# One expert's first 128 rows selected on TensorE instead of being read back from HBM, and the row loads moved to one queue

**Profiler page.** The page is one execution under the profiler, slowest core; times in us unless marked ns, Lnnn a source line. Parts: engine busy times, 40 slices in busy tenths (PEclk is TensorE's granted clock), DMA queues, the critical chain, the costliest instruction groups (busy, mean ns, idle before and its releaser), DMA issues. The chain is left out here.

```text
span 139.3 us, 3892 instructions
## 1 busy us (share of the span) xinstructions
PE 127.8 (92%) x1208; PEld 112.6 (81%) x1208; DVE 104.3 (75%) x416; ACT 73.5 (53%) x215; POOL 60.0 (43%) x98
## 2 busy tenths in 40 slices
PE   6899899999889999688999899999999999999970
PEld 6844799689639899567881889999999999999960
DVE  1469999989998877777582157888888889988580
ACT  5533415653367551665600026888787886986100
POOL 8900000011300034775778220476868777690150
PEclk9999999999999999999955559999999999999997
DMA  4999399999995008811121389897988751015405
GB/s 119 259 451 419 161 403 407 409 335 282 295 279 167 5 6 317 297 52 58 41 63 57 83 213 337 248 326 203 362 271 267 219 166 42 25 38 177 167 0 153
DMA packets 16423, 28.47 MB, mean 204 GB/s; under 512 B 1793, under 2 KB 9878, under 8 KB 16276
## 3 DMA queue, kind: packets, MB, share of 16 engines
q1 hardware_dynamic: 13700, 25.43, 55.4%
q0 software_dynamic: 1152, 2.07, 4.4%
q10 hardware_dynamic: 1552, 0.73, 2.1%
HBM read 19.55 MB, written 12.09 MB: 227 GB/s over the span
## 5 line engine op out<-in xcount | busy, mean ns | idle before, releaser
L1493 PE MATMUL ps<-w_all,hid 128*128 (+1 forms) x184 | 24.6, 277 | 0.0
L1493 PEld LDWEIGHTS ps<-w_all,hid 128*128 128x128 f32 x184 | 22.4, 192 | 0.6 <-issue 0.2
L507 POOL DMA_INDIRECT back<-kTm,xg x16 | 15.9, 996 | 14.0 <-ACT kTm L710 7.6
L1179 PE MATMUL ps<-zeros 128*128 128x128 f32 x118 | 19.1, 311 | 0.6 <-POOL SQ L494 0.6
L701 ACT ACTIVATE hid<-ps,D 128x128 f32<-128x128 f32 x48 | 13.6, 362 | 11.3 <-PE ps L1478 11.1
L1179 PEld LDWEIGHTS ps<-zeros 128*128 128x128 f32 x118 | 17.1, 221 | 2.7 <-POOL SQ L494 2.2
L464 POOL DMA_INDIRECT rows<-x2k,row_at x16 | 16.1, 1007 | 6.6 <-issue 3.6
L472 POOL TENSOR_TENSOR h<-h,tab 128x512 f32<-128x512 f32 x2 | 2.5, 1266 | 28.4 <-DVE tab L923 23.6
L1478 PE MATMUL ps<-xgT,D 128*128 128x128 f32 x96 | 13.6, 288 | 0.2 <-DVE xgT L1081 0.2
L1478 PEld LDWEIGHTS ps<-xgT,D 128*128 128x128 f32 x96 | 12.5, 203 | 0.6 <-DVE xgT L1081 0.6
L701 ACT ACTIVATE hid<-ps,last_parts 128x128 f32<-128x128 f32 x44 | 12.4, 362 | 0.0
(11 more groups left out here) (235 smaller groups left out, 279.4 us busy)
## 6 DMA issues: line engine op xcount, KB each, us to landing
rows<-blank SPq DMA_DIRECT2D x8, 589.5 KB, 6.7
D<-pack SPq DMA_DIRECT2D x12, 386.0 KB, 5.7
last_parts<-pack SPq DMA_DIRECT2D x11, 386.0 KB, 3.4
pack<-w1b SPq DMA_DIRECT2D x1, 2064.0 KB, 16.2
w_all<-w SPq DMA_DIRECT2D x1, 2048.0 KB, 12.1
back<-zeros SPq DMA_DIRECT2D x1, 1152.0 KB, 9.1
xg<-rows SPq DMA_DIRECT2D x16, 65.5 KB, 3.5
xT_oT<-patches SPq DMA_DIRECT2D x2, 512.0 KB, 5.9
```

Of the source, the lines that this page charges most:

```text
L507: nc.gpsimd.indirect_dma_start(back, bass.IndirectOffsetOnAxis(ap=xg[j][:, P:P + 1].bitcast(U32), axis=0), z[j], None, bounds_check=P * K ...
L1179: mm(ps[:, bank, 0:P], zeros[:, :], zeros[:, :], start=True, stop=True)
L1493: last = mm(ps[:, 6 + j % 2, 0:P], hid[j % 2][:, f, :], w2_all[:, bass.ds(expert_j, 1), f, :].rearrange("p a n -> p (a n)"), start=(f == 0 ...
```

**Starting point.**

| | before |
|---|---|
| time, median of 3 | 140.62 us |
| profiled execution, its own time | 141.1 us |
| its span | 139.3 us |
| TensorE busy | 127.8 us (92%) |
| VectorE busy | 104.3 us (75%) |
| ScalarE busy | 73.5 us (53%) |
| GpSimd busy | 60.0 us (43%) |
| mean granted clock of TensorE | 0.946 |

**Reference program.**

```python
xf = x.reshape(-1, D)                                  # D = 128
logits = xf @ router_w                                 # 8 experts
gate_vals, idx = jax.lax.top_k(logits, K)              # K = 2
gates = jax.nn.softmax(gate_vals, axis=-1)
for e in range(E):
    h = jax.nn.relu(xf @ w1[e] + b1[e]) @ w2[e] + b2[e]    # 128 -> 512 -> 128
    y = _layernorm(xf + h, gamma[e], beta[e])
    w = jnp.sum(jnp.where(idx == e, gates, 0.0), axis=-1)
    out = out + w[:, None] * y
```

**Modification.** The fixed slots now hold experts 1, 2, 0, 3, 4, so slot 0 is expert 1. For slot 0, VectorE multiplies the expert's column of choices with the ranks, which gives each token its place in the table, and compares it with the 128 row numbers; that makes a matrix of zeros and ones per tile. TensorE multiplies the nine tiles of normalised tokens by these matrices and so has slot 0's rows already turned, without HBM. Slot 0's two products are put around the beta products, ahead of the loop, which starts with slot 1. The count of zero products ahead of the loop falls from 8 to 2. All row loads are asked for by the SP queue (before: slots 0 to 6 by ScalarE's queue), in the order 2, 0, 1, 3, 4, 5 and so on; slot 0's rows are still loaded, for the residual and the gates. The comparisons that sum the last four slots are put at later turns of the loop.

```diff
+FIXED_EXPERT = [1, 2, 0, 3, 4]
+EARLY = 1
-        WARM, KEEP_WARM, REWARM = 16, [11, 12, 2, 2, 0, 5, 1, 2, 1, 3, 2], 8
+        WARM, KEEP_WARM, REWARM = 16, [11, 12, 2, 2, 0, 5, 1, 2, 1, 3, 2], 2
...
             expert_at(0)
-            tile_at(FIRST_ROWS - FIXED)
-            for j in range(SENT, SLOTS):
-                tile_at(j - FIXED)
-            for j in range(SENT, SLOTS):
+            tile_at(0)
+            for j in (2, 0, 1, 3, 4):
+                load_rows(sp, j, FIXED_EXPERT[j] * SEG)
+            for j in range(FIXED, FIRST_ROWS):
                 load_rows(sp, j, tile_at(j - FIXED))
-            for j in range(FIXED, FIRST_ROWS):
                 load_pack(j)
             sp.wait_ge(xg_loaded[row_sem(2)], 16)
             for j in range(FIRST_ROWS, SLOTS):
                 if j < SENT:
                     load_rows(sp, j, tile_at(j - FIXED))
                 load_pack(j)
+                if j == FIRST_ROWS + 1:
+                    for local in range(SENT, SLOTS):
+                        load_rows(sp, local, tile_at(local - FIXED))
...
+            act.wait_ge(xgT_ps, EARLY)
+            for j in range(EARLY):
+                nc.scalar.copy(xgT[j][:, :], ps[:, EARLY_BANK, j * P:(j + 1) * P]).then_inc(xgT_done, 1)
             act.wait_ge(gateT_ps, 1)
             nc.scalar.copy(gateT[0:E1, :], ps[0:E1, GATE_BANK, 0:P]).then_inc(gateT_done, 1)
-
-            act.wait_ge(slots_done, 2)
-            first_tiles = [j * SEG for j in range(FIXED)] + list(four_values(mybir.EngineType.Activation, tile_of, 0, EXPERTS * SEG))
-            for j in range(FIRST_ROWS):
-                load_rows(act, j, first_tiles[j])
...
+            def early_places(c):
+                a, b = ROUTED[c]
+                n = b - a
+                first = FIXED_EXPERT[0]
+                dve.wait_ge(place_ps, c + 1)
+                nc.vector.tensor_tensor(places_of_early(c), chosen[c][:, first:first + EARLY, :].rearrange("p e t -> p t e"),
+                                        ps[:, RANK_BANK[c], first * n:(first + EARLY) * n].rearrange("p (e t) -> p t e", t=n),
+                                        ALU.mult).then_inc(early_placed, 1)
+            def early_tables(c):
+                a, b = ROUTED[c]
+                n = b - a
+                dve.wait_ge(early_placed, c + 1)
+                nc.vector.tensor_tensor(early_rows[c], places_of_early(c).unsqueeze(3).to_broadcast([P, n, EARLY, P]),
+                                        row_no[:, :, :].unsqueeze(1).to_broadcast([P, n, EARLY, P]), ALU.is_equal).then_inc(early_set, 1)
...
             places(0)
+            early_places(0)
...
             normalise_group(3)
+            early_tables(0)
             choose(*ROUTED[2], 4, 2)
             rank_tables(2)
+            early_places(1)
+            early_tables(1)
             gates(2)
             places(2)
+            early_places(2)
+            early_tables(2)
...
-            PICK_AT = [0, 0, 1, 17]
+            PICK_AT = [9, 12, 15, 18]
...
+            def early_turned(a, b):
+                c = [part for part in range(PARTS) if ROUTED[part][0] <= a < ROUTED[part][1]][0]
+                pe.wait_ge(early_set, c + 1)
+                for t in range(a, b):
+                    last = mm(ps[:, EARLY_BANK, 0:EARLY * P], x2[:, t, :], early_rows[c][:, t - ROUTED[c][0], :, :].rearrange("p e r -> p (e r)"),
+                              start=(t == 0), stop=(t == NT - 1))
+                    if t == NT - 1:
+                        last.then_inc(xgT_ps, EARLY)
...
-            keep_warm(KEEP_WARM[10], 2)
+            early_turned(0, 1)
             rank(2)
...
-            keep_warm(2, 2)
+            early_turned(1, CLS + 1)
+            early_turned(*ROUTED[1])
+            early_turned(*ROUTED[2])
+
             pe.wait_ge(gates_done, 1)
...
-            pe.wait_ge(token_cols_set, 1)
-            keep_warm(REWARM, 7)
+            for j in range(EARLY):
+                first_product(j)
+            pe.wait_ge(gateT_done, 1)
+            pe.wait_ge(beta_sel_done, NT)
+            pe.wait_ge(count_steps, 1)
+            pe.wait_ge(xgT_done, EARLY)
+            mm(ps[0:1, 7, P:2 * P], gateT[0:E1, 0:1], beta_sel[0:E1, CLS, :], start=True, stop=True).then_inc(beta_ps, 1)
+            for c in range(CHUNKS):
+                mm(ps[:, [1, 0][c], :], gateT[0:E1, :], beta_sel[0:E1, CHUNK_AT[c]:CHUNK_AT[c] + CT, :].rearrange("p t d -> p (t d)"),
+                   start=True, stop=True).then_inc(beta_ps, 1)
+            pe.wait_ge(w2_loaded, 16)
+            for j in range(EARLY):
+                if j > 0:
+                    pe.wait_ge(base_done, 1)
+                second_product(j)
+            keep_warm(REWARM, 2)
             pe.wait_ge(slots_done, 2)
-            pe.wait_ge(w2_loaded, 16)
             pe.wait_ge(base_done, 3)
-            turn_slots(0)
-            for j in range(SLOTS + 1):
+            turn_slots(EARLY)
+            for j in range(EARLY, SLOTS + 1):
```

More of the change, by code:

```diff
@@ L53 @@
 PACK = HIDDEN + FT + 2 * P
-NW, FIRST_ROWS, ROW_SEMS = 10, 7, 12
+NW, FIRST_ROWS, ROW_SEMS = 10, 7, 10
 LN1_EPS, LN2_EPS, ATT_EPS, MOE_EPS = 1e-5, 1e-5, 1e-8, 1e-6
@@ L175, in vit_tower @@
         iota = sb("iota", [P, NT, EXPERTS])
+        row_no = sb("row_no", [P, EARLY, P])
         keep = [sb(f"keep{c}", [P, EXPERTS, b - a]) for c, (a, b) in enumerate(ROUTED)]
@@ L206, in vit_tower @@
         Q_BANK, K_BANK, XN_BANK = [0, 0], [1, 1], [3, 3]
-        WARM, KEEP_WARM, REWARM = 16, [11, 12, 2, 2, 0, 5, 1, 2, 1, 3, 2], 8
-        TABLES = 9 + PARTS
-        X2_BANK, X2_AT, LG_BANK, RANK_BANK, COUNT_BANK, GATE_BANK = [5, 5, 0, 4], [0, GT * P, 0, 0], [6, 1, 5], [2, 3, 6], 0, 7
+        WARM, KEEP_WARM, REWARM = 16, [11, 12, 2, 2, 0, 5, 1, 2, 1, 3, 2], 2
+        TABLES = 10 + PARTS
+        EARLY_BANK = 0
+        PLACE_AT = [(3, 2 * P), (3, 3 * P), (6, 2 * P)]
+        X2_BANK, X2_AT, LG_BANK, RANK_BANK, COUNT_BANK, GATE_BANK = [5, 5, 0, 4], [0, GT * P, 0, 0], [6, 1, 5], [2, 3, 6], 1, 7
         LG_AT, CLS_COL_BANK = [2 * GT * P - (CT + 2) * SW, 0, 0], 7
@@ L228, in vit_tower @@
         kTm_flat = kTm[:, :, :, :].rearrange("p i a r -> p (i a r)")
+        xsT_flat = xsT[:, :, :, :].rearrange("p i a r -> p (i a r)")
+        early_rows = [x.rearrange("p (t e r) -> p t e r", e=EARLY, r=P) for x in (
+            xsT_flat[:, 0:(CLS + 1) * EARLY * P], kTm_flat[:, 0:GT * EARLY * P], kTm_flat[:, GT * EARLY * P:2 * GT * EARLY * P])]
         z = [(kTm_flat, gT)[b // 16][:, b % 16 * P:(b % 16 + 1) * P] for b in range(SLOTS)]
@@ L299, in vit_tower @@
         z_sent = sem("z_sent")
+        early_placed, early_set = sem("early_placed"), sem("early_set")
         token_cols_set, picked, picked_sums = sem("token_cols_set"), sem("picked"), sem("picked_sums")
@@ L367, in _ @@
             for j in range(FIXED):
-                sp.dma_start(packed[j], pack[:, j, :]).then_inc(pack_loaded[j], 16)
+                sp.dma_start(packed[j], pack[:, FIXED_EXPERT[j], :]).then_inc(pack_loaded[j], 16)
             sp.wait_ge(rows_blank, 16 * (EXPERTS + 1))
@@ L438, in _ @@
             nc.gpsimd.memset(ones[:, :], 1.0).then_inc(tables_set, 1)
+            nc.gpsimd.iota(row_no[:, :, :], [[SEG * P, EARLY], [1, P]], FIXED_EXPERT[0] * SEG * P, 0, allow_small_or_imprecise_dtypes=True
+                           ).then_inc(tables_set, 1)
             for c in range(PARTS):
@@ L702, in units @@
                                          bias=packed[j % NW][:, HIDDEN + f:HIDDEN + f + 1]).then_inc(hid_done, 1)
+            for j in range(EARLY):
+                units(j)
             def deviation(j):
@@ L710, in scaled @@
                 nc.scalar.activation(z[j], u[j % 2][:, :], ACT.Copy, scale=yg[j % 2][:, 0:1]).then_inc(z_done, 1)
-            for j in range(SLOTS + 2):
+            for j in range(EARLY, SLOTS + 2):
                 if j >= 2:
@@ L995, in places, with places_of_early, step, slot_counts @@
                     nc.vector.tensor_reduce(row_at[:, :, a:b], hot_place[:, :, a:b, :], AX.X, ALU.add).then_inc(row_at_done, 1)
-            def slot_tiles():
-                def step(n):
-                    dve.wait_ge(count_steps, n)
+            def places_of_early(c):
+                n = ROUTED[c][1] - ROUTED[c][0]
+                bank, at = PLACE_AT[c]
+                return ps[:, bank, at:at + n * EARLY].rearrange("p (t e) -> p t e", e=EARLY)
+            def early_places(c):
[12 more added lines that the diff above has]
+                                        row_no[:, :, :].unsqueeze(1).to_broadcast([P, n, EARLY, P]), ALU.is_equal).then_inc(early_set, 1)
+            def step(n):
+                dve.wait_ge(count_steps, n)
+            def slot_counts():
                 dve.wait_ge(place_ps, PARTS + 1)
@@ L1013, in slot_tiles, with slot_tables @@
                                         ).then_inc(count_steps, 1)
+            def slot_tables():
                 step(5)
@@ L1068, in _, with turned @@
```

(17 more changed lines are left out.)

**Estimate beforehand.** The prediction took the wait for rows, then nearly gapless TensorE work from slot 1's first product, as the bound. It summed 140.62 - 1.4 (earlier start) + 0.5 (clock) = 139.7 us, 8 times in 10 between 138.6 and 140.9.

**After the run.** Run time stayed within half a per cent, up by 0.4%.

The kernel after the change takes 141.12 us (median of 42 runs) against 140.57 us before (42 runs). The ratio is 1.004, with a 95% interval of 1.0025 to 1.0055: it became slower by about half a microsecond. The traced execution took 141.21 us, its span 139.4 us, and TensorE's mean granted clock was 0.969 (before: 0.946). Times here are medians of all runs of a kernel; ratios and intervals leave out the few runs in a slower state and go by runs of the kernel before made alongside (medians 140.57 to 140.80 us). Slot times and spans are those of one traced execution.

A forecast was written before the change was run, and what follows sets the result against it.

The forecast's parts named there:

- the likeliest case: Whole kernel: 139.7 us; chances 0.50 faster by over 0.5%, 0.34 within 0.5%, 0.16 slower by over 0.5%.
- The step that failed: In the slot loop: only slot 1's first product's start counts (83.53 us before), as TensorE then works almost without a gap.
- The first term: Ahead of the last row addresses: the second part's VectorE product and comparison cost 0.6 us, as GpSimd had no slack.
- The second term: Around the loop's start: TensorE, at half clock, is free near 81.5 us; about 0.5 us of the lead goes back.
- The way to a slower kernel that I named: Around the loop's start: fewer zero products make the clock rise 3 us later, costing 1.5 us more; time 141.2 us.

**Why the prediction was wrong.**

I forecast 139.7 us, faster by 0.9 us, as the likeliest case; measured were 141.12 us, 0.55 us slower than before and outside the range of 138.6 to 140.9.

**The main cause.** The change does start the slots earlier: slot 2's first product comes at 82.11 us instead of 85.26, or 84.68 in a second trace of the kernel before. It gives most of this back between slots 7 and 11. The change also puts the row loads of the last four slots, with the reads of their computed tile numbers into registers, into the middle of the SP queue, which feeds the slot loop. The gap between two requests for weights there grows from 4.0 to 8.5 us, the next slots' rows land late, TensorE's weight loads wait 0.53 and 0.85 us for them, and from slot 7's first product to slot 11's it takes 10.17 us (91.65 to 101.82), against 7.77 in the kernel before. With the same four loads at addresses that needed no register reads they took 7.58 us and the kernel 138.94 us; with the loads and their reads moved to ScalarE's queue, and nothing else changed, the kernel took 139.56 us, and these slots again 7.58 us.

**The step that failed** is the first: that only the start of slot 1's first product counts, because behind it TensorE works almost without a gap. That was read from the kernel before, and it was true there: TensorE shows no wait for rows in its loop. A gap of about 4 us does no harm to the earlier loop either; with the four loads moved away it was 3.8 us and no wait was left. It took the longer gap and the earlier loop together: slot 9's rows landed at 93.90 us, and the kernel before turned that slot's rows only at 96.53 us, so its loop would, by an estimate from these two rows, not have waited. A change that both makes the loop earlier and gives its feeding queue more to do had to be followed into the loop. The diff showed the loads in their new place, and I priced only the requests ahead of slot 1.

**The comparisons** on VectorE that sum the last four slots (0.82 us each) were left out of the forecast's sum. Three of them ran beside the slow first slots before; now all four stand in turns of the loop. Cut to 128 of 1,152 columns, and nothing else changed, they give back 0.75 us in the loop of the one trace taken, and the kernel took 140.40 us, which is not clear of noise. They are the smaller part.

**The start was forecast too late, by two terms.** I put slot 1's first product at 82.1 us, with its rows landing near 81.3 and TensorE free near 81.5; it came at 81.00. The first term is the 0.6 us that the new VectorE work was to cost ahead of the stores. It did not arise: GpSimd's last store began at 75.03 us, against 74.91 before. I had taken the store at 69.76 us for the first that needs the last part's addresses, but that one is the next, at 71.08 us, and the addresses had been ready at 69.66 us. The second term is the clock: I had TensorE do slot 0's work and the beta products at half clock and counted another 0.5 us as lost to the clock in the loop's first slots, but the granted clock was 0.97 in 76 to 80 us, where it had been 0.50. The way to a slower kernel that I named, a later rise of the clock, was not what happened; that its 141.2 us lies next to the measured 141.12 is chance.

**The second half of the gain was not in the sum.** Slot 0's second product also leaves the loop, so the step from slot 1 to slot 2 is 1.11 us instead of 1.90. The lead at slot 2 was 3.15 us (2.57 against the second trace of the kernel before), where I had forecast 1.4 for slot 1 and nothing more behind it; the losses later, 2.78 us in the loop and 0.47 behind it, used it up.

**What stays open.** TensorE's waits for rows are 1.4 us of the 2.6 us by which slots 7 to 11 take longer than with known addresses. Another 1.0 us stands ahead of the second products of slots 7 and 9, as time in which TensorE waited for nothing that the profile shows. These are the slots before which TensorE's own queue reads expert numbers into registers, and in the kernel with known addresses the time is gone from slots 7 and 9; that the reads are hidden only while the queue runs ahead is argued, not shown. Behind slot 22's start the changed kernel takes 0.47 us more than the kernel before (0.80 against its second trace). The comparison at turn 18, which stands on the chain that ended last, may be why; but with known addresses, and the comparison left in place, that time was 15.70 us, near the 15.55 and 15.22 of the kernel before, so the cause is not shown.

**What to carry to other kernels.**

A change that makes a loop start earlier takes slack from the queue that feeds it: look at the gaps between that queue's requests, in the kernel before, and count what the change adds to them. A load at a computed address costs its queue the register reads as well as the request, so such loads belong where the queue has slack, not where the loop is about to catch up with it. Work moved from an idle stretch into a loop whose engines are nearly full is not free either: with the four comparisons in consecutive turns a slot took 2.4 us instead of 1.9, three times in a row.

**What was not expected of the hardware.**

The register reads are the costly part of a load at a computed address: a group of four took 1.3 us in the SP queue, and each request behind it 0.33 us. The load itself is the lesser part: one instruction brings all four numbers in 0.31 us (0.30 to 0.49 us over the groups of tile numbers), and the rest is an instruction of about 0.15 us for each number, with short ones between. The Trainium skill, in "Runtime: NRT & Kernel Launch", section "Instruction fetch mechanics", puts a register load at about 200 ns a register; by that figure four would take an estimated 0.8 us. The trace does not bear that out for these numbers, which lie in on-chip memory: 0.31 us for the four.

Spreading loads over two queues did not make them independent. With the four local loads asked for by ScalarE's queue at the same time, slot 1's rows came 0.9 us later, although the SP queue began its requests no later (77.29 us against 77.39). The Trainium skill, in "DMA: Bandwidth & Descriptors", section "Issuing engines are not separate DMA queues", says that loads started by different engines run on the same 16 DMA engines and mix; this trace agrees. The same section calls the issuing time that a second queue saves usually small beside the transfer itself; here, with the register reads in it, moving the four loads was worth 1.56 us of the kernel's time.

TensorE's granted clock around the start of the loop differed from kernel to kernel and from one execution to the next of the same kernel: in the kernel before it was 0.60 and 0.84 in 80 to 84 us in two traces, and slot 2 started 0.6 us earlier in the second. In one run it was 1.00 in 76 to 80 us, with TensorE busy for 2.12 of 4 us, and 0.57 in the next 4 us.
